# Layer norm statistics of three x tiles from a second load, by row statistics of VectorE

## The diff under test

For x tiles 4, 5 and 6 a second copy of the tokens is loaded, with a token to a partition (128 x 2 x 2048 for the 256 tokens, cast to bf16, 1 MB written each), into two buffers that lie where attention's output comes later. VectorE's `bn_stats` and `bn_aggr` give mean and variance of each token, ScalarE gives 1/std with a token to a partition. VectorE multiplies the identity by the means and by 1/std, and two products with a matrix of ones spread the diagonals to all partitions. For these tiles the sums by products, the squares and `by_token` are gone; the order of the units is kept, and the order of the other work on each engine is changed around them: `scale` of tiles 0 to 3 moves later.

```diff
 GpSimd (DMA issue)
-            for i in range(2, NX):
+            load_x(2)
+            load_x(3)
+            for k, i in enumerate(BY_ROW):          # (4, 5, 6)
+                if k == 1:
+                    e.wait_ge(t_s1, 3)
+                if k == 2:
+                    e.wait_ge(s_mv, 2)
+                e.dma_start(out=xt_s[k % 2].rearrange("p (t w) -> p t w", w=D), in_=xt_d[k]).then_inc(d_xt[k], 16)
                 load_x(i)
+            load_x(7)
 VectorE
+            def row_moments(i, k):
+                n = BY_ROW.index(i)
...
+                for j in range(4):
+                    e.bn_stats(out=bn_s[:, (4 * k + j) * 6:(4 * k + j + 1) * 6],
+                               in_=xt_s[n % 2][:, k * D + j * 512:k * D + (j + 1) * 512]).then_inc(s_bn, 1)
+                e.wait_ge(s_bn, 8 * n + 4 * k + 4)
+                o = 2 * (2 * n + k)
+                e.bn_aggr(out=mv_s[:, o:o + 2], in_=bn_s[:, 24 * k:24 * k + 24]).then_inc(s_mv, 1)
+            def diagonals(i):
...
+                for k in range(2):
+                    o = 2 * (2 * n + k)
+                    e.tensor_scalar(dm_s[:, k * 128:(k + 1) * 128], eye_s[:], mv_s[:, o:o + 1], 1.0,
+                                    ALU.mult, ALU.mult).then_inc(s_dm, 1)
+                e.wait_ge(a_rt, n + 1)
+                for k in range(2):
+                    e.tensor_scalar(dr_s[:, k * 128:(k + 1) * 128], eye_s[:], r_s[:, 2 * i + k:2 * i + k + 1], 1.0,
+                                    ALU.mult, ALU.mult).then_inc(s_dr, 1)
...
             centre(3)
-            scale(0)
+            row_moments(4, 0)
             by_token(2)
-            mean_parts(4)
-            scale(1)
+            row_moments(4, 1)
             square_parts(3)
+            diagonals(4)
             centre(4)
-            mean_parts(5)
             by_token(3)
             evict_kq("K", 1)
+            row_moments(5, 0)
+            evict_kq("Q", 1)
+            row_moments(5, 1)
+            diagonals(5)
             centre(5)
-            square_parts(4)
-            mean_parts(6)
-            evict_kq("Q", 1)
+            scale(0)
+            row_moments(6, 0)
+            row_moments(6, 1)
+            diagonals(6)
             centre(6)
-            scale(2)
-            by_token(4)
-            scale(3)
-            square_parts(5)
+            evict_kq("K", 2)
+            scale(1)
             mean_parts(7)
             centre(7)
-            by_token(5)
-            square_parts(6)
+            scale(2)
+            scale(3)
             square_parts(7)
-            evict_kq("K", 2)
-            by_token(6)
             scale(4)
-            scale(5)
             by_token(7)
             evict_kq("K", 3)
+            scale(5)
             scale(6)
             scale(7)
 ScalarE
+            def row_rstd(i):
+                n = BY_ROW.index(i)
+                e.wait_ge(s_mv, 2 * n + 2)
...
+                e.activation(lt_s[:], mv_s[:, 4 * n:4 * n + 4].rearrange("p (k v) -> p k v", v=2)[:, :, 1], AF.Ln,
+                             bias=c_s[:, 1:2]).then_inc(a_lt, 1)
+                e.wait_ge(a_lt, n + 1)
+                e.activation(r_s[:, 2 * i:2 * i + 2], lt_s[:], AF.Exp, bias=c_s[:, 2:3], scale=-0.5).then_inc(a_rt, 1)
+            def spread_rstd(i):
+                e.wait_ge(t_s2, i + 1)
+                e.activation(rb_s[:, i * TW:(i + 1) * TW], bank(2)[:, 0:TW], AF.Copy).then_inc(a_rstd, 1)
 TensorE
+            def spread(i):
+                n = BY_ROW.index(i)
+                e.wait_ge(s_mean, i)
+                e.wait_ge(s_dm, 2 * n + 2)
+                e.matmul(bank(1)[:, 0:TW], lhsT=ones_s[:], rhs=dm_s[:], start=True, stop=True).then_inc(t_m2, 1)
+                e.wait_ge(s_sp, 4)
+                e.wait_ge(a_rstd, i)
+                e.wait_ge(s_dr, 2 * n + 2)
+                e.matmul(bank(2)[:, 0:TW], lhsT=ones_s[:], rhs=dr_s[:], start=True, stop=True).then_inc(t_s2, 1)
...
             unit = pro_v(7)
             next(unit)
             square_parts(3)
-            mean(4)
             both(unit)
             variance(3)
-            mean_parts(5)
-            both(pro_kq("K", 1))
+            unit = pro_kq("K", 1)
+            next(unit)
+            spread(4)
+            both(unit)
             by_token(3)
-            mean(5)
...
+            both(pro_kq("Q", 1))
             both(pro_v(8))
-            by_token(4)
             unit = pro_v(9)
             next(unit)
-            square_parts(5)
+            spread(5)
+            both(unit)
+            both(pro_v(10))
+            both(pro_v(11))
+            unit = pro_kq("K", 2)
+            next(unit)
+            spread(6)
+            both(unit)
+            both(pro_v(12))
             mean_parts(7)
+            unit = pro_v(13)
+            next(unit)
+            mean(7)
             both(unit)
...
```

More of the change, by code:

```diff
@@ L32 @@
 NP = 5
+BY_ROW = (4, 5, 6)
+BY_SUM = (0, 1, 2, 3, 7)
 PRO = (("V", 0), ("V", 1), ("V", 2), ("V", 3), ("K", 0), ("Q", 0), ("V", 4), ("V", 5), ("V", 6), ("V", 7), ("K", 1),
@@ L98, in build @@
     eye_d = nc.dram_tensor("eye", [128, 128], BF16, kind="ExternalInput").ap()
+    xt_d = nc.dram_tensor("xt", [len(BY_ROW), 128, 2, D], F32, kind="ExternalInput").ap()
     y_d = nc.dram_tensor("y", [D, SO], F32, kind="ExternalOutput").ap()
@@ L125, in build @@
         warm_s = sb("warm_s", [128, 1], F32)
+        bn_s = sb("bn_s", [128, 2 * 4 * 6], F32)
+        mv_s = sb("mv_s", [128, 2 * 2 * len(BY_ROW)], F32)
+        lt_s = sb("lt_s", [128, 2], F32)
+        dm_s = sb("dm_s", [128, TW], BF16)
+        dr_s = sb("dr_s", [128, TW], BF16)
         bb_s = sb("bb_s", [128, NC_], F32)
@@ L137, in build @@
         rb_s = scr[:, 8 * TW:16 * TW]
+        xt_s = (attn_s[:, 12 * 1024:16 * 1024], attn_s[:, 0:XT])
         stg_s = v_s[:, 0:NT * 512].bitcast(F32)
@@ L153, in build @@
         d_x = [sem(f"d_x{i}") for i in range(2 * NX)]
+        d_xt = [sem(f"d_xt{i}") for i in range(len(BY_ROW))]
         d_wv = [sem(f"d_wv{i}") for i in range(4)]
@@ L160, in build @@
         d_aw, d_bw, d_bb, d_eye = (sem(n) for n in ("d_aw", "d_bw", "d_bb", "d_eye"))
+        s_bn, s_mv, s_dm, s_dr, a_lt, a_rt = (sem(n) for n in ("s_bn", "s_mv", "s_dm", "s_dr", "a_lt", "a_rt"))
         s_const, s_mp, s_mean, s_cen, s_sp, s_r, s_kq, s_xn, s_ev, s_rt, s_coll, s_norm, s_y = (
@@ L308, in mean_parts @@
             def mean_parts(i):
-                e.wait_ge(t_m1, i + 1)
+                e.wait_ge(t_m1, BY_SUM.index(i) + 1)
                 if i >= 1:
@@ L321, in centre @@
                 for half in range(2):
+                    if i in BY_ROW:
+                        e.wait_ge(d_x[2 * i + half], 16)
                     e.tensor_sub(xchunks(i, half), xchunks(i, half), rows(mb_s, i % 2)).then_inc(s_cen, 1)
             def square_parts(i):
-                e.wait_ge(t_s1, i + 1)
+                e.wait_ge(t_s1, BY_SUM.index(i) + 1)
                 if i >= 1:
@@ L330, in by_token @@
             def by_token(i):
-                e.wait_ge(t_r, i + 1)
+                e.wait_ge(t_r, BY_SUM.index(i) + 1)
                 e.tensor_copy(r_s[:, 2 * i:2 * i + 2], bank(3)[:, TW:TW + 2]).then_inc(s_r, 1)
+            def row_moments(i, k):
+                n = BY_ROW.index(i)
+                if k == 0:
+                    e.wait_ge(d_xt[n], 16)
+                if n >= 1:
+                    e.wait_ge(s_mv, 2 * n)
+                for j in range(4):
[6 more added lines that the diff above has]
+                n = BY_ROW.index(i)
+                e.wait_ge(d_eye, 16)
+                e.wait_ge(s_mv, 2 * n + 2)
+                if n >= 1:
+                    e.wait_ge(t_s2, i)
+                for k in range(2):
[6 more added lines that the diff above has]
+                                    ALU.mult, ALU.mult).then_inc(s_dr, 1)
             def evict_kq(kind, s):
@@ L347, in scale @@
                 e.wait_ge(a_rstd, i + 1)
-                e.wait_ge(a_sq, 2 * i + 2)
+                if i in BY_SUM:
+                    e.wait_ge(a_sq, 2 * BY_SUM.index(i) + 2)
                 e.wait_ge(s_cen, 2 * i + 2)
@@ L484, in square @@
                     if i >= 2:
-                        e.wait_ge(t_s1, i - 1)
+                        e.wait_ge(t_s1, 4 if i == 7 else i - 1)
                     o, q = i * XT + half * (XT // 2), (i % 2) * XT + half * (XT // 2)
@@ L494, in rstd @@
                 e.activation(ln_s, bank(3)[:, 0:TW], AF.Ln, bias=c_s[:, 1:2]).then_inc(a_ln, 1)
-                e.wait_ge(a_ln, i + 1)
+                e.wait_ge(a_ln, BY_SUM.index(i) + 1)
                 e.activation(rb_s[:, i * TW:(i + 1) * TW], ln_s, AF.Exp, bias=c_s[:, 2:3],
                              scale=-0.5).then_inc(a_rstd, 1)
+            def row_rstd(i):
+                n = BY_ROW.index(i)
+                e.wait_ge(s_mv, 2 * n + 2)
+                if n >= 1:
+                    e.wait_ge(a_rt, n)
```

(69 more changed lines are left out.)

## The computation

```python
xn = (x - mean(x)) / sqrt(var(x) + 1e-5)                 # over the 2048 features
q, k, v = xn @ Wq.T, xn @ Wk.T, xn @ Wv.T                # 16 heads of 128
attn = softmax(q @ k.T * 128 ** -0.5) @ v                # per head
base = xn @ W_base.T + b_base
e = argmax(softmax(xn @ router_W.T))                     # one of 8 experts
delta = (onehot(e) * (xn @ A.T)) @ Bw
y = x + attn @ Wo.T + base + 2 * delta                   # x: 4 x 2048 x 2048, f32
```

## The kernel as it stood

| what | value |
|---|---|
| time, median of 3 runs (lowest to highest) | 1065.8 us (1065.48 to 1067.15) |
| profiled execution: its time, its span on the slowest core | 1066.58 us, 1064.5 us |
| TensorE busy over the span | 1041.0 us, 98% |
| VectorE, ScalarE busy over the span | 356.7 us (34%), 368.4 us (35%) |
| granted TensorE clock, every slice | full |
| x to xn_s, 512 KB each, median from issue to landing | 43.5 us |
| first product on weights starts (chain of waits) | 23.42 us |
| last unit of the prologue ends, first score product starts (chain of waits) | 119.09 us |
| VectorE busy in 50 to 65, 65 to 80, 80 to 95 us | 10.65, 8.96, 10.93 us |
| DMA share, and GB/s, in 80 to 95 us and in 95 to 110 us | 0.42 and 72, 0.00 and 1 |

### Profiler output for the unedited kernel

How to read it: one execution, slowest core, us unless ns; L and a number is a source line. 1 busy time by engine, 2 the same in 40 slices (tenths; PEclk the granted TensorE clock), 3 DMA queues, 4 the chain that set the end, 5 groups by cost and what they waited for, 6 DMA issues and landing times.

```text
span 1064.5 us, 14433 instructions; the slowest of 8 cores (1062.9 to 1064.5 us)
## 1 busy us (share of the span) xinstructions
PE 1041.0 (98%) x5145; PEld 479.7 (45%) x5145; DVE 356.7 (34%) x544; ACT 368.4 (35%) x338; POOL 52.3 (5%) x102
## 2 busy tenths in 40 slices
PE   3999999999999999999999999999999999999998
PEld 1444444444444444444444444444445444444445
DVE  2265433333333333333333333344445210111011
ACT  3356234343443434343434344355556400000000
POOL 5000100000010000000000000001000000000000
PEclk9999999999999999999999999999999999999999
DMA  9992450202033220202520202212522186776631
GB/s 134 171 172 42 60 99 1 40 1 40 2 64 61 35 35 6 41 1 40 80 40 1 40 6 34 37 45 32 89 40 41 21 172 147 156 148 149 137 101 40
DMA packets 27923, 69.15 MB, mean 65 GB/s; under 512 B 2896, under 2 KB 11344, under 8 KB 27856
## 3 DMA queue, kind: packets, MB, share of 16 engines
q0 software_dynamic: 14112, 51.42, 30.1%
q1 hardware_dynamic: 8992, 8.43, 2.8%
q10 hardware_dynamic: 4752, 8.39, 2.1%
HBM read 111.26 MB, written 8.39 MB: 112 GB/s over the span
## 4 chain that ended last, share of the span: by engine, by line
PE 97%; DMA 2%; DVE 0%; issue 0%; POOL 0%; DVEq 0%; POOLq 0%
PE PPJ L780 19%; PE PPJ L799 16%; PE PAV L854 10%; PE P L837 10%; PE PPJ L789 10%; PE P L754 5%; PE P L911 5%; PE PPJ L754 3%; PE PPJ L911 3%; PE PAV L754 2%; PE PAV L911 2%; PE PPJ L631 2%; PE PAV L631 2%; DMA w_s<-wv 2%; PE PAV L643 1%; PE PAV L667 1%
## 5 line engine op out<-in xcount | busy, mean ns | idle before, releaser
L547 ACT ACTIVATE p_s<-P,c_s 128x1024 bf16<-128x1024 f32 x256 | 284.3, 1112 | 397.3 <-PE P L837 332.2
L780 PE MATMUL PPJ<-xn_s,w_s 128*128 128x512 bf16 x960 | 228.1, 379 | 0.0
L410 DVE TENSOR_TENSOR sum_s<-sum_s,p_s 128x1024 bf16<-128x1024 bf16 x240 | 164.7, 686 | 110.1 <-ACT p_s L547 109.5
L799 PE MATMUL PPJ<-w_s,xn_s 128*128 128x512 bf16 x768 | 179.5, 379 | 0.0
L837 PE MATMUL P<-q_s,k_s 128*128 128x512 bf16 x512 | 152.3, 379 | 0.0
L854 PE MATMUL PAV<-p_s,v_s 128*128 128x512 bf16 x512 | 151.9, 379 | 0.2 <-DVE attn_s L415 0.2
L780 PEld LDWEIGHTS PPJ<-xn_s,w_s 128*128 128x128 bf16 x960 | 93.9, 98 | 113.3
L799 PEld LDWEIGHTS PPJ<-w_s,xn_s 128*128 128x128 bf16 x768 | 75.2, 98 | 90.6
L789 PE MATMUL PPJ<-xn_s,w_s 128*128 128x512 bf16 x480 | 113.9, 379 | 0.0
L837 PEld LDWEIGHTS P<-q_s,k_s 128*128 128x128 bf16 x512 | 49.9, 98 | 60.6 <-issue 0.9
L854 PEld LDWEIGHTS PAV<-p_s,v_s 128*128 128x128 bf16 x512 | 49.7, 98 | 58.8 <-issue 1.1
(11 more groups left out here) (99 smaller groups left out, 570.7 us busy)
## 6 DMA issues: line engine op xcount, KB each, us to landing
xn_s<-x POOLq DMA_DIRECT2D x16, 512.0 KB, 43.5
w_s<-wv POOLq DMA_DIRECT2D x16, 512.0 KB, 13.9
w_s<-wk POOLq DMA_DIRECT2D x16, 512.0 KB, 7.1
w_s<-wq POOLq DMA_DIRECT2D x16, 512.0 KB, 9.7
v_s<-x SPq DMA_DIRECT2D x32, 256.0 KB, 4.6
w_s<-wb POOLq DMA_DIRECT2D x16, 512.0 KB, 6.5
w_s<-wo POOLq DMA_DIRECT2D x16, 512.0 KB, 8.0
y<-v_s ACTq DMA_DIRECT2D x31, 256.0 KB, 3.9
```

Source lines behind the costliest of these rows:

```text
L410: e.tensor_add(sumbuf(h), sumbuf(h), pbuf(g)).then_inc(s_coll, 1)
L547: e.activation(pbuf(g), PS[turn(h, t) % 2][:], AF.Exp, bias=c_s[:, 0:1], scale=SCALE).then_inc(a_turn, 1)
L780: last = e.matmul(two(out), lhsT=wk(h + 1, c), rhs=xslice(c, idx), start=(c == 0), stop=(c == NC_ - 1))
L799: last = e.matmul(out, lhsT=xtok(c, idx), rhs=wv(c), start=(c == 0), stop=(c == NC_ - 1))
```

## On the chip

Change in run time: -0.28%.

The changed kernel takes 1062.62 us, against 1065.73 us for the kernel before; here and below a time is the median of the fast runs, without those in which the cores of a die were granted a lower clock (three of eight after, two of eight before; with them the medians are 1063.06 and 1066.32 us). The ratio is 0.9972, with a 95% interval of 0.9961 to 0.9984. On 1065.8 us that is 3.0 us less (1.7 to 4.2): faster, inside the stated range, and less than the 3.8 us forecast.

What follows compares the result with a forecast made beforehand. The prediction took TensorE to bound the prologue: 6 to 6.8 us removed, less some 1 us for new products, left about 5.5; less 1 to 2.5 us of waits for VectorE, about 4 us less: 1062.0 us, between 1060.0 and 1065.6.

Steps and rivals of the forecast that it cites:

- TensorE bounds the prologue: Prologue from 23.42 us on: TensorE is busy nearly throughout, so time taken by the small statistics products is paid in full.
- The size of what is removed: TensorE, tiles 4 to 6: sums, squares, joins and transposes take 2.0 us for one tile, 6 to 6.8 us for three.
- Six new products: TensorE: six added bf16 products of 256 columns, 0.11 us each, with waits some 1 us in all.
- VectorE's load: VectorE: 24 row statistics at 0.6 to 0.7 us, some 16 us, plus 2 us of diagonals, less 3 us of copies.
- The slow way: VectorE: a row statistic takes 1222 ns, TensorE stops about 10 us more, time near 1071 us; slower had chance 0.12.
- it fits narrowly: VectorE: the added work fits, but diagonals of tiles 5 and 6 come late; TensorE gives back 1 to 2.5 us.
- the walk along VectorE's order: Following VectorE's order: diagonals of tile 5 come about 0.8 us, of tile 6 about 1.5 us after TensorE wants them.
- The second load costing nothing: Loads: 3.1 MB more written, 18 us at 173 GB/s; x tile 7 lands near 90 us, wanted near 98; no cost.

## Looking back

### Why the prediction came out nearly right

The main cause of the outcome is TensorE's time for the small statistics products of three tiles, 6.9 us on the path that sets the end; 2.9 us of it is given back in waits for VectorE and 0.7 us in the new products. From the last common place of the two kernels to the first product of attention the stretch fell from 57.63 to 54.11 us on every core, 3.52 us. Removed products, new products and new waits make -6.9 + 0.7 + 2.9 = -3.3; with a wait of 0.3 us of the kernel before, which is gone, it is -3.6. So the account holds to 0.2 us, and no closer. The time fell by 3.0 us (1.7 to 4.2); 3.8 us were forecast.

- That TensorE bounds the prologue (the stage ahead of attention), so that what its products take is paid in full: shown. With the products put back on constant operands, and all else as changed, the kernel took 1.0018 of the kernel before (1.0009 to 1.0027): the whole gain was gone, and 1.9 us more.
- The size of what is removed, forecast as 6 to 6.8 us: 6.9 us. With the products put back the stretch grew by 5.41 us while 1.52 us of waits went.
- Six new products, forecast as 1 us with waits: 0.11 us each, 0.66 us. The Trainium skill (FP8 and Floating Point Precision, TensorE Precision Notes) says that true FP32 takes 4 passes through the array. This trace agrees: the f32 join of 256 columns that was removed took 0.43 us, the bf16 product of 256 columns in its place 0.11 us.
- VectorE's load, 16 us of statistics and 2 us of diagonals by estimate: 14.7 us, with 1.6 us of aggregation and 2.5 us of diagonals, 18.8 in all; less the copies that went, VectorE's busy time rose by 14.5 us (15 by the estimate). A row statistic on 128x512 ran 0.60 us behind the one before it (2.47 us for four, 677 ns for one), within the estimate of 0.6 to 0.7. The slow way, 1222 ns each and 1071 us, did not come. The 8.96 of 15 us that the prediction read as VectorE's load there is of 65 to 80 us; tile 6's statistics ran at 85 to 91 us, and in 80 to 95 us the kernel before had 10.93 of 15.
- That it fits narrowly and tiles 5 and 6 come 0.8 and 1.5 us late: 0.65 and 1.34 us. With half of the row statistics left out these waits vanished and the stretch was 1.52 us shorter; with the scaling of tile 0 moved behind tile 6's statistics tile 6's waits vanished and it was 0.95 us shorter. So the cause of these waits is VectorE's order and load, not the data. In both kernels smaller waits took their place: 0.47 us for a centred tile, and in the second 0.30 us at the first product of attention.
- The step that failed is the end of the walk along VectorE's order: it stopped at tile 6 and put the waits at 1 to 2.5 us; 2.9 us were measured, of which tile 7 takes 0.88. Its mean is still made by products, but the joining product moved into the middle of a unit, and the next unit needs the tile centred. So the join, VectorE's copy and its first subtraction must fit into 0.43 us and half a unit of 1.73 us, 2.16 us; from the start of the join to the start of that next unit 3.04 us passed. That the total came out near all the same is in part luck: the 0.88 us is more than the 0.3 to 0.8 us by which the gain fell short, and the rest was made good by removed products worth a little more, and new ones costing a little less, than estimated.
- The second load costing nothing: in the changed kernel no wait of TensorE in the stretch names a load on any core, and where tile 6's statistics were allowed to start 2.7 us earlier they did. But it has an indirect price that the prediction did not count. On core 7 x tile 7 landed at about 93.6 us in place of 75.4 (near 90 was forecast). In the kernel before, tile 7's sums stood at 84.43 us; with the loads in this order they could not stand there without a wait, and they stand at 97.82 us. From there little room is left to the unit that needs tile 7 centred, due at 102.27 us; whether a place between 93.6 and 97.82 us would give the 0.88 us back was not tried.

Of tile 7's 0.88 us a part is open: VectorE's copy of the mean came 1.14 us after the start of the join, and 0.77 us in the two faster variants, where the wait was 0.51 us. The chain shows 0.41 us there in which VectorE waited for nothing that the profile shows, and no run asked for it.

### What to carry to other kernels

Where one engine runs without a gap, price a change as removed products less waits, and take the waits from the order of every engine that has to answer, unit by unit to the end of the stretch, not only where new work stands. A wait that is removed can uncover a smaller one behind it. Work that can wait, like the scaling of tile 0 here, goes behind work that the bound engine is about to ask for: moving 2.3 us of it gave 0.95 us. A transfer that nobody waits for can still set the order, since what is queued behind it lands later. To compare kernels that differ by tenths of a per cent, measure between two instructions behind the first loads; here that agreed on eight cores to 0.03 us while the interval of the times was 2.5 us wide.

### What the runs showed of the hardware

A row statistic over 512 bf16 elements in SBUF took 677 ns alone, about what a 128x512 eviction from PSUM took (686 ns); whether f32 in SBUF would take longer no run shows. The Trainium skill (VectorE: DVE Perf Modes, the section on the TRN2 errata) says that VectorE pays a fixed cost per instruction for operands in SBUF, and gives 691 ns for an f32 addition of 512 elements. The trace agrees in kind: an aggregation over 24 values to a partition took 264 ns, and over 12 values, with half of the row statistics left out, 209 ns.

Sixteen products of 256 columns that each use 32 columns of the array took 0.55 us together, 0.034 us each, where one of full width took 0.11 us: by that the sums were already at a third of what full-width products would have taken (an estimate), and the two f32 joins (0.43 us each or more) were nearly half of the 2 us that a tile paid.
